# A graph network step: the gathers of the last 91 edge blocks moved beside the recurrent cell, and the first stage cut to the gather table

## The edit

- Stage 1 loads `x` in batches of 8 tiles, keeps the scale and bias of every row and writes the pairs only.
- Pass A loads `x` again and normalizes, stores and transposes each group itself; it carries 2 blocks a group (QA) as before.
- Pass B carries 10 blocks a group (QB) instead of 14. Blocks 0 to 299 are summed in the mixer.
- The cell gathers and sums the last 91 blocks, 4 beside each group, in 24 slots. Its buffers for the sums, the rows and the PSUM of sums and output become single ones. Group g+1 is read from `keep_red` while later blocks are still to come; a closing loop redoes, one after the other, all groups from the first that was read too early (from the last group at the least). For these inputs the bounds of the blocks make it one pass, for group 24.

```diff
...
 E = 200000
 SC = 4
 RING = 4
-SA, SB = 2, 14
+SA, SB = 12, 4
+QA, QB = 2, 10
...
 assert VALID <= (TPG - 1) * P and TPG == 4
-assert FILLED > GROUPS * SA + (GROUPS - 1) * SB and FILLED < SUPER
+TAIL = FILLED - GROUPS * SA
+
+assert SA == QA + QB and GROUPS * SA < FILLED <= GROUPS * SA + (GROUPS - 2) * SB
...
-        x = [m.sb(f"x{u}", [P, TPG, D], F32) for u in range(2)]
-        xn = [m.sb(f"xn{u}", [P, TPG, D], F32) for u in range(2)]
-        pair = [m.sb(f"pair{u}", [P, TPG, 2, D], F16) for u in range(2)]
-        xT = [m.sb(f"xT{u}", [P, KT, G], F32) for u in range(2)]
...
+        x = [m.sb(f"x{u}", [P, BATCH, D], F32) for u in range(2)]
+        xn = [m.sb(f"xn{u}", [P, BATCH, D], F32) for u in range(2)]
+        pair = [m.sb(f"pair{u}", [P, BATCH, 2, D], F16) for u in range(2)]
...
             def _(sp):
-                sp.dma_start(x[0][:, :, :], rows(a["x"], 0)).then_inc(x_in[0], 16)
+                def load(b):
+                    sp.dma_start(x[b % 2][:, 0:size_of(b), :], rows_of(a["x"], b)).then_inc(x_in[b % 2], 16)
+
+                load(0)
+                load(1)
...
+                for b in range(BATCHES):
+                    if b + 2 < BATCHES:
+                        sp.wait_ge(normed, b + 1)
+                        load(b + 2)
+                    sp.wait_ge(low_done, b + 1)
+                    sp.dma_start(rows_of(d["pairs"], b), pair[b % 2][:, 0:size_of(b), :, :].rearrange(
+                        "p j h d -> p j (h d)")).then_inc(pair_out[b % 2], 16)
...
             def _(act):
                 load_mix_weights(act, a, keep)
-
...
+                for b in range(BATCHES):
+                    n, u = size_of(b), b % 2
+                    act.wait_ge(stats, (b + 1) * STAT_STEPS)
+                    wait(act, low_done, b - 1)
+                    for j in range(n):
+                        t = b * BATCH + j
                         ins = act.activation(xn[u][:, j, :], x[u][:, j, :], ACT.Identity,
...
+                                             scale=keep["rs"][:, t:t + 1], bias=keep["nb"][:, t:t + 1])
                     ins.then_inc(normed, 1)
...
+                    act.wait_ge(normed, b + 1)
+                    wait(act, pair_out[u], 16 * (b // 2))
+                    act.activation(pair[u][:, 0:n, 1, :], xn[u][:, 0:n, :], ACT.Copy, scale=PAIR
                                    ).then_inc(high_done, 1)
...
+                def store_turned(g, u):
+                    sp.wait_ge(xT_done, g + 1)
+                    sp.dma_start(d["xnT"][g], xT[u][:, :, :]).then_inc(xT_out[u], 16)

...
                 def group_a(g, u, i, more):
+                    sp.wait_ge(normed, g + 1)
+                    sp.dma_start(rows(d["xn"], g), xn_rows[u]).then_inc(rows_out[u], 16)
+                    if not (isinstance(g, int) and g == 0):
+                        if more:
+                            load_x(g + 1, 1 - u)
+                    store_turned(g, u)
                     if more:
-                        wait(sp, super_done, SA * g)
+                        wait(sp, super_done, QA * g)
                         edges_a(g + 1, 1 - u)
-                        wait(sp, kv_mm, TPG * g)
-                        sp.dma_start(xT[1 - u][:, :, :], d["xnT"][g + 1]).then_inc(xT_in[1 - u], 16)
-                    else:
...
+                def turn_rows(g, u):
+                    pe.wait_ge(normed, g + 1)
+                    wait(pe, xT_done, g)
+                    for k in range(KT):
+                        for j in range(TPG):
+                            ins = pe.transpose(pbf[:, k, j * P:(j + 1) * P],
+                                               xn_rows[u][:, j, k * P:(k + 1) * P], keep["ident"][:, :])
+                    ins.then_inc(turned, 1)
+
...
+                    if more:
+                        turn_rows(g + 1, 1 - u)
...
                 def group_b(g, u, i, more):
-                    turn(g, after=not (isinstance(g, int) and g == 0))
-                    segment(super_b(i, u, 0), alone=not more)
+                    def edges(q):
+                        segment(super_b(i, u, q), alone=not more)
...
-                    segment(super_b(i, u, 1), alone=not more)
-                    if more:
-                        query(g + 1, 1, after=more)
-                    segment(super_b(i, u, 2), alone=not more)
...
+                    edges(2)
                     feed(g, 2, more, after=more)
...
-                    for j in range(TPG):
-                        feed_back(g, j, more)
-                        segment(super_b(i, u, 10 + j), alone=not more)
+                        project_out(g + 1)
+                    edges(7)
+                    feed_back(g, 0, more, after=more)
+                    edges(8)
+                    feed_back(g, 1, more, after=more)
+                    feed_back(g, 2, more)
...
+                def normalize(g, u, i):
+                    act.wait_ge(x_in[u], 16 * (i + 1))
+                    wait(act, rows_out[u], 16 * i)
+                    wait(act, turned, g - 1)
+                    for j in range(TPG):
+                        ins = act.activation(xn_rows[u][:, j, :], x_rows[u][:, j, :], ACT.Identity,
+                                             scale=keep["rs"][:, bass.ds(g * TPG + j, 1)],
+                                             bias=keep["nb"][:, bass.ds(g * TPG + j, 1)])
+                    ins.then_inc(normed, 1)
+
+                def take_turned(g, u, i):
+                    act.wait_ge(turned, g + 1)
+                    wait(act, kv_mm, TPG * (g - 1))
+                    wait(act, xT_out[u], 16 * i)
+                    for k in range(KT):
+                        ins = act.activation(xT[u][:, k, :], pbf[:, k, :], ACT.Copy)
+                    ins.then_inc(xT_done, 1)
...
                 def group_a(g, u, i, more):
                     for j in range(TPG):
@@ -785,8 +837,13 @@
                         wait(act, kphi_done, TPG * g + j - 1)
                         act.activation(kex[j % 2], kb[j % 2], ACT.Exp)
                         act.activation(kre[j % 2], kb[j % 2], ACT.Relu).then_inc(kv_act, 1)
+                        if j == 0 and more:
+                            normalize(g + 1, 1 - u, i if u == 0 else i + 1)
+                        if j == 2 and more:
+                            take_turned(g + 1, 1 - u, i if u == 0 else i + 1)
...
+def each_slot(eng, slot):
+
+
+    slot(0, 0, 0)
+    slot(1, 1, 0)
+    with eng.Fori(1, PAIRS - 1) as i:
+        slot(i * 2, 0, i)
+        slot(i * 2 + 1, 1, i)
+    slot(GROUPS - 3, 0, PAIRS - 1)
+    slot(GROUPS - 2, 1, PAIRS - 1)
...
-        x, mid1 = (room[s][:, 0:TPG * D].rearrange("p (j d) -> p j d", j=TPG) for s in range(2))
-        mid = [mid0, mid1]
+
+        x, mid = (room[s][:, 0:TPG * D].rearrange("p (j d) -> p j d", j=TPG) for s in range(2))
...
+        px = m.ps("px", [P, KT * G])
+        p_red = px[:, :].rearrange("p (k n) -> p k n", k=KT)
+        p_out = px[:, :].rearrange("p (j d) -> p j d", j=TPG)
+        p_relT = px[0:RELS, 0:G]
         p_gate = [m.ps(f"gate{q}", [P, G]) for q in range(4)]
-        p_out = m.ps("out", [P, TPG, D])
-        p_relT = p_out[0:RELS, 0:2, :].rearrange("p a d -> p (a d)")
+        p_r, p_z, p_in, p_hn = p_gate
...
+                def slot(g, u, i):
+                    if zeroth(g):
                         return
...
                     sp.wait_ge(sum_done, g)
-                    sp.dma_start(rows(d["all"], g - 1), mid[1 - u][:, :, :]).then_inc(stored[1 - u], 16)
...
+                    sp.dma_start(rows(d["all"], g - 1), mid).then_inc(stored, 16)
+                    sp.wait_ge(stored, 16 * g)
+                    load_rows(g)
...
+                with sp.Fori(0, count) as r:
+                    g = sp.snap(at, min_val=0, max_val=GROUPS - 1)
+                    sp.reg_add(at, at, 1)
+                    sp.dma_start(xT[0][:, :, :], d["xnT"][g]).then_inc(redo_in, 16)
+                    sp.dma_start(x, rows(a["x"], g)).then_inc(redo_in, 16)
+                    sp.dma_start(mid, rows(d["mid"], g)).then_inc(redo_in, 16)
+                    sp.wait_ge(sum_done, LAST + 2 + r)
+                    sp.dma_start(rows(d["all"], g), mid).then_inc(stored, 16)
+                    sp.wait_ge(stored, 16 * (LAST + 2 + r))
+                    sp.sem_inc(redone, 1)
...
+                def slot(g, u, i):
+                    hidden_new(g, u, 0, after=not zeroth(g) and present(g - 1, SB - 1))
+                    reset_gate(g, u, 0)
+                    input_new(g, u, 0)
+                    update_gate(g, u, 0)
+                    if present(g, 0):
+                        segment(super_c(i, u, 0), alone=zeroth(g))
+                    if not zeroth(g):
+                        turn_back(g - 1, g + 1, after=present(g, 0))
+                    if present(g, 1):
+                        segment(super_c(i, u, 1))
+                    reset_gate(g, u, 1, after=present(g, 1))
+                    input_new(g, u, 1)
```

(229 more changed lines are left out.)

535 lines of the change are left out of this document (293 added, 242 removed).

## The program it belongs to

```python
xn = layernorm(x)
msg = xn[src] + relvectors[edge_type]          # 200000 x 256
red = segment_sum(msg, dst, 12500)             # dst is sorted, denser at low nodes
gru = gru_cell(red, xn)                        # gi = red @ w_ih.T, gh = xn @ w_hh.T, r, z, n
mix = mixer(xn)                                # linear attention over all rows, then a 256-1024-256 MLP
x = x + gru + mix
x = x + experts(layernorm(x))                  # 8 experts of three 256 x 256 layers, softmax gates
```

## Baseline

| | us |
|---|---|
| median of 3 runs | 4757.42 (4747.78 to 4758.3) |
| the profiled execution | 4750.67, span 4748.9 |
| stage 1 ends, pass A begins (first read of its edges) | 206 |
| pass B begins (last pass-A work ends) | about 505 |
| cell begins (first weight load) / ends (last store) | 2367 / 2933 |
| busy: TensorE, VectorE, ScalarE, GpSimd | 4175, 2733, 1911, 1610 |

### Its profile

How to read it: one execution, slowest core, us unless ns; L and a number is a source line. 1 busy time by engine, 2 the same in 40 slices (tenths; PEclk the granted TensorE clock), 3 DMA queues, 4 the chain that set the end, 5 groups by cost and what they waited for, 6 DMA issues and landing times. The chain is left out here.

```text
span 4748.9 us, 76633 instructions
## 1 busy us (share of the span) xinstructions
PE 4174.6 (88%) x21992; PEld 3215.5 (68%) x21993; DVE 2733.0 (58%) x6452; ACT 1911.1 (40%) x3006; POOL 1610.0 (34%) x1570
## 2 busy tenths in 40 slices
PE   2499888888888888888799997899999999999999
PEld 1255555555555565555577776688888888888888
DVE  6655555555555555555456565566566566566565
ACT  4422211211212111121133333566666666666666
POOL 2166577777777777777400000000000000000000
PEclk9999999999899998999899998899999999999999
DMA  8744344443444434344323232100000000000000
GB/s 276 251 137 131 105 125 121 125 126 120 125 122 122 122 117 123 117 124 125 91 84 102 93 100 96 41 10 18 18 9 18 18 9 18 18 9 18 18 9 16
DMA packets 237091, 406.84 MB, mean 86 GB/s; under 512 B 36296, under 2 KB 169328, under 8 KB 236912
## 3 DMA queue, kind: packets, MB, share of 16 engines
q0 software_dynamic: 75072, 205.10, 14.5%
q1 hardware_dynamic: 155392, 182.69, 12.0%
q10 hardware_dynamic: 6448, 17.30, 0.9%
HBM read 326.04 MB, written 78.91 MB: 85 GB/s over the span
## 5 line engine op out<-in xcount | busy, mean ns | idle before, releaser
L547 POOL DMA_INDIRECT mix_msg<-xn_pairs,mix_edge_b x1364 | 1384.9, 1015 | 443.6 <-issue 417.4
L1737 DVE TENSOR_TENSOR moe_act_lo<-moe_act,moe_act_hi 128x512 fp32r<-128x512 f32 (+1 forms) x800 | 540.6, 683 | 537.5 <-ACT moe_act_hi L1615 535.1
L1615 ACT ACTIVATE moe_act<-moe_ps_h,moe_shift,moe_scale 128x512 f32<-128x512 f32 (+1 forms) x800 | 619.2, 774 | 416.6 <-PE moe_ps_h L1457 359.8
L583 PE MATMUL mix_ps_seg<-mix_msg,mix_hot 128*128 128x272 f16 x1948 | 503.3, 296 | 289.9 <-DMA mix_msg<-xn_pairs,mix_edge_b 204.3
L1615 ACT ACTIVATE moe_act_hi<-moe_ps_h,moe_shift,moe_scale 128x512 fp32r<-128x512 f32 (+1 forms) x800 | 611.3, 764 | 0.0
L583 PEld LDWEIGHTS mix_ps_seg<-mix_msg,mix_hot 128*128 x1948 | 199.3, 102 | 498.6 <-issue 459.3
L869 DVE TENSOR_TENSOR keep_red<-mix_ps_seg,keep_red x488 | 213.3, 437 | 505.0 <-PE mix_ps_seg L585 504.1
L585 PE MATMUL mix_ps_seg<-mix_msg,mix_hot 128*128 128x256 f16 x1948 | 498.3, 288 | 0.0
L1457 PE MATMUL moe_ps_y<-moe_w_hi,moe_act_hi 128*128 128x256 f32 x1568 | 440.7, 281 | 5.5 <-DVE moe_x L1743 2.7
L1457 PE MATMUL moe_ps_y<-moe_w_lo,moe_act_hi 128*128 128x256 f32 x1568 | 437.9, 279 | 0.0
L1457 PE MATMUL moe_ps_y<-moe_w_hi,moe_act_lo 128*128 128x256 f32 x1568 | 437.3, 279 | 0.0
(11 more groups left out here) (217 smaller groups left out, 7437.1 us busy)
## 6 DMA issues: line engine op xcount, KB each, us to landing
mix_xT<-xn_turned SPq DMA_DIRECT2D x51, 512.0 KB
mix_msg<-xn_pairs,mix_edge_b POOLq DMA_INDIRECT x1364
norm_x<-in_x SPq DMA_DIRECT2D x25, 512.0 KB, 5.7
xn_rows<-norm_xn SPq DMA_DIRECT2D x25, 512.0 KB, 3.1
xn_turned<-norm_xT ACTq DMA_DIRECT2D x25, 512.0 KB, 5.1
xn_pairs<-norm_pair SPq DMA_DIRECT2D x25, 512.0 KB, 4.5
mix_xn<-xn_rows SPq DMA_DIRECT2D x25, 512.0 KB, 3.9
gru_xT<-xn_turned SPq DMA_DIRECT2D x25, 512.0 KB, 3.3
```

Source lines behind the costliest of these rows:

```text
L547: pool.indirect_dma_start(msg[c.ring][:, k, 0:2 * D], None, d["pairs"], bass.IndirectOffsetOnAxis(edge[c.u][:, c.q, 0, k:k + 1], 0)).then_ ...
L583: pe.matmul(to[:, 0:RW], on[:, k, :], msg[c.ring][:, k, D:MW], start=(k == 0), stop=False)
L1615: ins = act.activation(t[:, b, 0:tiles * P], p_h[l][b][:, 0:tiles * P], ACT.Relu, scale=scale[:, l, c:c + 1], bias=shift[:, l, c:c + 1])
L1737: dve.tensor_tensor(act_lo[l][e % 2][:, b, 0:tiles * P], act_f[l][:, b, 0:tiles * P], act_hi[l][e % 2][:, b, 0:tiles * P].bitcast(F32), AL ...
```

## Forecast, written ahead of the run

TensorE was taken to bound the parts touched, most weakly the long gather part (second mixer pass). From 4757 us, minus 420 (second pass) and 80 (first stage), plus 75 (first pass) and 228 (cell), gave 4560 us, range 4450 to 4660.

## Timing with the edit

Faster: a run takes 3.3% less time than it did.

The changed kernel takes 4594.6 us (median of 4 runs, 4587.7 to 4606.6) beside 4754.1 us before: a ratio of 0.9668, 95% interval 0.9644 to 0.9692. The profiled execution took 4593.6 us, its span is 4591.8.

| stage | before | after | difference |
|---|---|---|---|
| 1, normalizing | 205.8 | 131.4 | -74.4 |
| pass A | 305.9 | 357.7 | +51.7 |
| pass B | 1855.1 | 1395.4 | -459.7 |
| cell | 569.4 | 877.1 | +307.7 |
| experts | 1812.7 | 1830.3 | +17.6 |

The account below looks back on a forecast made before the run.

Parts of the forecast that it names:

- its term for the cell: Cell: 25 us setup, 24 slots of 30 us and 45 for one group redone: 790 instead of 562, 228 added.
- the main cause: Second mixer pass: moving 91 blocks cuts GpSimd to 1100 us against 1280 of TensorE, from 1500 against 1407; 420 saved.
- the prediction's slower case: Cell slots stretched to 35 us (348 added), second pass saving only 340 us: about 4760; chance of slower 0.06.
- 160 of 454 us: Second mixer pass: of 319 us idle plus 135 estimated slow clock, 160 stay; pass at 1440 us.
- 80 saved and 75 added: First stage, then bound by VectorE near 135 us: 80 saved; first mixer pass, transposes, visits and waits: 75 added.
- VectorE's own chain of work sets the slot: Cell, rival in both reordering runs: waits reappear elsewhere; under 30 us gained by reset first, under 20 by late counts.

## Looking back

### Why the prediction was right in its sum and wrong in its term for the cell

The prediction gave 4560 us (4450 to 4660); 4594.6 was measured. The direction and the main cause held; the cell was sized 80 us too short, and that the sum came within 35 us is in part luck.

**The main cause.** Pass B, the mixer's second pass over the rows, fell by 460 us, because with 14 blocks a group it had been paced by GpSimd's gathers and with 10 it is not. With half of the transfers left out, and no matmul, the kernel before lost 273 us in pass B; the changed kernel lost 34 us by the same cut. The difference, 240 us, is the pace. The other 220 us go with the 139 visits that left (a visit is the product of one block for one node tile, 8 matmuls) and with the one-hot waits beside them; what the new order of pass B's other products gave is in them and was not measured alone. The cell took the same 91 blocks for 181 us (with them left out it was that much shorter).

**Pass B.** The prediction set GpSimd's time, 4.4 us a block, against TensorE's own work (1500 against 1407 us before, 1100 against 1280 after) and let 160 of 454 us of idle time and slow clock stand. By the same account 1395 - 1010 - 297 x 0.91 = 115 us stayed, so the stage gained 40 us more than forecast. The comparison of the two products pointed the right way, and the prediction's slower case, in which the idle time stays, is refuted for this stage. But the 4.4 us was too low. GpSimd's transfers of pass B, before and after (count, busy us, mean ns, idle us before them):

```profile
L547 POOL DMA_INDIRECT mix_msg<-xn_pairs,mix_edge_b x1364 | 1384.9, 1015 | 443.6 <-issue 417.4
L564 POOL DMA_INDIRECT mix_msg<-xn_pairs,mix_edge_b x1000 | 1030.2, 1030 | 353.5 <-issue 325.7
```

A transfer keeps GpSimd 1.02 us, and in the timeline (1099 to 1125 us) 0.30 us pass before each next one although nothing holds it, so four of them are 5.3 us. The 341 blocks before are some 1790 us of the stage's 1855: GpSimd hardly ever stood still. The 250 blocks after are some 1330 us of 1395, beside TensorE's 1280. So the change brought the two about level, not GpSimd far below, and the 160 us, which no sum in the prediction gave, came near by judgement.

**Stage 1 and pass A.** 80 saved and 75 added were forecast, 74 and 52 measured. With two full-size streams fewer VectorE is busy 110 of stage 1's 131 us. In pass A the 52 us divide into 27 of transposes (25 x 1.09), 8 for nine more visits, 10 of longer waits for the keys (29.5 us after, 19.7 before) and the rest, chiefly for the first group. The waits behind ScalarE, which now also normalizes, and the extra transfers were priced too high: VectorE, which makes the keys, waits 31.1 us for ScalarE's exponentials where it waited 22.3, and at a DMA share of 0.61 TensorE waited for no gather. These two parts alone made the kernel 27 us faster (4733.9 against 4760.9).

**The cell, the term that failed.** A slot is one group of the cell with four blocks beside it. Forecast were slots of 30 us: a group as before, 5 us of visits, and 3 us of waits, chiefly for the single buffer of the hidden product; 34.5 us were measured, the length that the prediction had kept for its slower case (35), and the cell was 308 us longer instead of 228. The wait that was named is there, but it is one of three. Between 2100 and 2500 us, 11.6 slots, TensorE stood 27.1 us for the hidden product, 21.7 for the counts, whose PSUM the output shares, and 11.6 for one-hots: 5.2 us a slot. And the slow clock was left out of this term, although it had been counted in pass B: the granted clock in these slots was 0.94. About half of the waits, 23 of 45 for the hidden product and the counts, had slow matmuls close behind them; behind one of 2.8 us nine matmuls started 0.42 us apart instead of 0.23, which is 1.7 us.

Putting the reset product ahead of the hidden one took the kernel to 4537.6 us; with the counts put behind the update product too it was 4492.6 us with slots of 30.1 us and a clock of 1.00. Of the 4.4 us that a slot lost, about 2.7 were standing and the rest the slow clock (TensorE's busy time for the same products fell from 29.4 to 27.6 us a slot). So these two waits and their clock make up the miss. That VectorE's own chain of work sets the slot is refuted as far as those 4.4 us go; the one-hot waits that grew from 20 to 44 us in the cell suggest that VectorE is next. One group redone alone was put at 45 us and takes 43 (from the store at 2714.9 us to the one at 2758.2).

The Trainium skill, "TensorE: Matmul & The Clock Gate", section "HAM oscillation — how this bites in real kernels", tells of a matmul kernel in which each wait for a transfer makes the next stretch of matmuls start at the low clock. The traces here agree only in part: 23 of the 45 waits, here for VectorE, were followed by it, and the clock rose from 0.94 to 1.00 when they went, but 22 were not, one of 2.87 us among them.

**The experts.** They were to stay; they took 17.6 us longer (see the last section).

The differences of the terms, in us: -40 (pass B), +6 (stage 1), -23 (pass A), +80 (cell), +18 (experts), together 41, and -157 in the spans against -197 forecast. That pass B and pass A were priced too high hid most of what the cell was priced too low.

### What to carry to other kernels

Where several producers feed TensorE in turn, write down for each stage the producer's time per item times items beside TensorE's own work; moving items out of the stage where the producer is longer gains more than their work, and only until the two cross (here at about 10 blocks a group). Count the producer's gaps between items too, not only its busy time: here they were 0.30 of every 1.32 us. When work is put beside an engine that was never idle, list each buffer that becomes single and find what TensorE does while the last reader is in its queue: each such wait costs itself and, for about half of them here, slow matmuls behind it. Order the products so that a long one without that dependence stands in front.

### What was not expected of the hardware

The experts' code is the same in both kernels, and so is their work, but each turn of their loop (two groups) takes 144.3 us instead of 142.4. At the head of each turn TensorE now stands, and nothing is shown to release it:

```profile
3113.62 0.49 PE L1772 MATMUL moe_ps_h<-moe_f_hi,moe_w_hi 128*128 128x512 f32 x1 [1.90 <-issue]
```

In the stretch from 2911 us to the end these are ten waits, and they make the 17.6 us with what follows them; the kernel before had none:

```profile
PE moe_ps_h L1772 <- issue: 16.3, 10, 1.9
```

All five kernels with the new cell's code ahead of the experts show it, the one without any block in the cell too; the three with the old cell (before, half of the transfers, first stage alone) do not. It goes with the traffic of the instruction queue (queue, kind: packets, MB, share), first the kernel before, then the changed one:

```profile
q8 instruction: 36, 0.59, 0.0%
```
```profile
q8 instruction: 129, 2.11, 0.2%
```

Both are 16 KB a packet (0.59 MB / 36, 2.11 MB / 129); it is 36 in each kernel without the wait, and 127 to 129 in the five with it. The profile does not say whose instructions this queue brings. The Trainium skill, "Runtime: NRT & Kernel Launch", section "Instruction fetch mechanics", says that a taken branch to code outside the pages at hand must wait for these to be fetched. The packets and the waits at the loop's head are in keeping with that. That the length of the code ahead of the loop decides it is a reading of eight traces; no run here moved that code by itself, so it stays open.
